# Far decays as VectorE products, three rounding buffers, and first weight casts on ScalarE, in an eight-core S4D, attention and expert layer

## The chip, the cores and the metric

One Trainium2 chip. The program runs on 8 cores that do not talk to each other: each computes 2 of the 16 batch entries. The time is the device time in microseconds (us) of the slowest core. Engines of a core: TensorE (PE, with PEld its weight loads), VectorE (DVE), ScalarE (ACT), GpSimd (POOL), and SyncE (SP), which here only issues transfers. PSUM is written by TensorE; VectorE and ScalarE read and write it.

## What is computed

Three layers, each added to its input. Cut to the core:

```python
# 1. S4D kernel: H = 128 channels, N = 64 states, 1024 lags
dtA = (-exp(inv_A_real) + 1j * A_imag) * dt[:, None]
Cc  = B * C * (exp(dtA) - 1.0) / A
V   = exp(dtA[:, :, None] * arange(1024))
h   = 2.0 * einsum('chn,hnl->chl', Cc, V).real
# 2. attention: 32 heads, ALiBi, causal
h = h + attention(layernorm(h), w_qkv, b_qkv, w_out, b_out)
# 3. dense layer + top-2 of 8 low-rank experts
h = h + ffn(layernorm(h), gate_w, base_w, base_b, lora_A, lora_B)
```

## The kernel before

**The S4D stage.** The exponent of a lag l = 64a + b is split, so that exp(dtA l) = E(a) V(b). `dec[:, b, :]` is the decay of lag b (0 to 63) for 128 channels: one ScalarE exponential of the step `sig`, scaled by b, for each b. The 128 channels are cut into 8 chunks of 16 (k = 0 to 7). For each chunk, GpSimd makes `w` (L376 twice, L380 once: products of `G` and `E` and their sum), and VectorE and ScalarE make `V`: VectorE adds the turns (`add_turns`, L489), ScalarE rounds them (`rounds`, L642), VectorE subtracts the rounded part (`wrap`, L494), ScalarE takes the sine (`sines`, L646), and VectorE multiplies it by the decay in two halves (`multiply`, L543 and L544). TensorE's `product(k)` (L765, 32 matmuls of 64 columns in the trace) combines w and V; ScalarE (`leave`, L654) and, for some chunks, VectorE (`leave_odd`, L534) copy the result to `h`. `rounds(k)` waits until the buffer of chunk k - NR has been used up by `wrap`.

**The first normalisation.** `turn_rows(0)` (L775) turns the first half of h after chunk 3, VectorE measures it (L550) and computes the factors (ten tiny instructions), ScalarE keeps a copy (`keep_rows`, L660) and normalises the even half (`normalise_even`, L664), VectorE the odd half (L576), and `turn_back(0)` (L788) turns it back. The second half of h (chunks 4 to 7) goes the same way later.

**Weights.** They come as 20 units of 1 MB (V: units 0 to 3; Q: 4; K: 5; ...). Every unit is split for fp32-precision matmuls into a high part (a cast of 128x2048) and a low part (raw minus high). GpSimd makes the low parts of `LOW_ON_POOL`, in four pieces of 512 each (L180); VectorE makes the rest in one instruction (L187). TensorE then projects (L1007): `VA.0` uses units 0 and 1, `VB.0` units 2 and 3, `VA.1` units 0 and 1 again, Q0 and Q1 unit 4, K0 and K1 unit 5. Three terms each: high x high, high x low, low x high.

**What sets the order.** Nothing is scheduled automatically. Each engine runs its instructions in the order written and waits on semaphores. After the projections come eight rounds of attention, filled with further projections, then the output projection and the last layer. ScalarE's function tables are loaded by instructions that are put ahead of the first function of another table (`ACT_TABLE_LOAD`).

Of the kernel before, what the change touches and what calls it, by code (L numbers as in the profile page):

```python
# [13 lines left out]
ACT = mybir.ActivationFunctionType  # L14
# [24 lines left out]
NM = NB // 2  # L39
NJ = 8  # L40
NI = NM // NJ
NV, NW, NR = 4, 4, 2
LEAD = 11
FIRST_COPY, ROUNDS_AT = 24, 56
POOL_SUMS = tuple(range(NCH))
SHARED = (2, 3, 6, 7)
NQ = 4
WARM_UP = 8
HS = SEQ // 2

UNIT = 2048
# [4 lines left out]
NU, NSLOT = len(UNITS), 7  # L56
FREE_SLOTS = 3
POOL_PIECE = 512
LOW_ON_POOL = [0, 2, 3, 5] + list(range(6, NU))
LOW_ON_DVE = [u for u in range(NU) if u not in LOW_ON_POOL]  # L60


# [12 lines left out]
    ([("O0", 1, 3)], [("O0", 3, 4)], [("O0", 4, 6)]),  # L75
]

ACC = ["VA.0", "VB.0", "VA.1", "Q0", "K0", "Q1"] + [name for parts in FILL for part in parts for name, a, b in part if b == ALL3]
ACC_AT = {name: k for k, name in enumerate(ACC)}

FREED_BY = dict(zip(range(NSLOT, NU - 1), ("VA.1", "VA.1", "VB.1", "VB.1", "Q1", "K1", "K3", "Q3", "K5", "Q5", "K7", "Q7")))
# [24 lines left out]
def spread(ap, dim, n):  # L106
    shape = list(ap.shape)
    shape.insert(dim, n)
    return ap.unsqueeze(dim).broadcast_to(shape)
# [47 lines left out]
def slot_of(u):  # L157
    return u % NSLOT
# [9 lines left out]
def weight_high_dve(nc, dve, M, S, u):

    k = slot_of(u)  # L170
    dve.wait_ge(S.w_in[k], 16 * (u // NSLOT + 1))
    nc.vector.tensor_copy(M.high[k][:, :], M.raw[k][:, :]).then_inc(S.w_high, 1)


def weight_low_pool(nc, pool, M, S, u):
    k = slot_of(u)
    pool.wait_ge(S.w_high, u + 1)
# [24 lines left out]
def s4d_and_norm(nc, block, M, S, banks, pack, biases, weights):  # L202
# [26 lines left out]
    dec_e = E2  # L229

    fine_at = banks[:, 6:8, :].rearrange("p b (j s) -> p (b j) s", s=SEQ)
    coarse = banks[:, 4, :].rearrange("p (i s) -> p i s", s=SEQ)

    whole_c = V[0][:, 0:NM, :].rearrange("p b s -> p (b s)").rearrange("p (i s) -> p i s", s=SEQ)
# [11 lines left out]
    sig_ready, u_ready, den_chain, f_chain = sem("sig_ready"), sem("u_ready"), sem("den_chain"), sem("f_chain")  # L246
    tanh_ready, grown_chain, k_chain, g_chain = sem("tanh_ready"), sem("grown_chain"), sem("k_chain"), sem("g_chain")
    coarse_chain, coarse_ready, fine_chain, fine_ready = sem("coarse_chain"), sem("coarse_ready"), sem("fine_chain"), sem("fine_ready")
    decayed_e, decayed = sem("decayed_e"), sem("decayed")
    e_whole, frac_e, sin_e, trig, sined = sem("e_whole"), sem("frac_e"), sem("sin_e"), sem("trig"), sem("sined")  # L250
    summed = sem("summed")
    e1_ready, swapped, e2_ready, g_ready = sem("e1_ready"), sem("swapped"), sem("e2_ready"), sem("g_ready")
# [98 lines left out]
    @block.gpsimd  # L351
    def _(pool):
        steps = [0]

        def link(ins):
            steps[0] += 1
            ins.then_inc(pchain, 1)
            pool.wait_ge(pchain, steps[0])

        nc.gpsimd.memset(M.mean_w[:, :], 1.0 / DM).then_inc(consts, 1)  # L360
        link(nc.gpsimd.memset(M.ident[:, :], 0.0))
        nc.gpsimd.affine_select(out=M.ident[:, :], in_=M.ident[:, :], compare_op=ALU.not_equal, fill=1.0,
                                base=0, pattern=[[-1, P]], channel_multiplier=1).then_inc(consts, 1)
        link(nc.gpsimd.memset(M.swap[:, :], 0.0))
        for base, entry in ((NSTATE, 1.0), (-NSTATE, -1.0)):
            link(nc.gpsimd.affine_select(out=M.swap[:, :], in_=M.swap[:, :], compare_op=ALU.not_equal, fill=entry,
                                         base=base, pattern=[[-1, P]], channel_multiplier=1))
        pool.sem_inc(consts, 1)

        pool.wait_ge(g_ready, 2)  # L370
        for k in range(NCH):
            pool.wait_ge(e2_ready, 1 + k // (NCH // 2))
            if k >= NW:
                pool.wait_ge(filled, k - NW + 1)
            for w, G, E in ((w1, G1, E1), (w2, G2, E2)):
                ins = ptt(out=w[k % NW][:, :, :, :], in0=spread(G[:, :, chunk(k)].rearrange("p c s -> p s c"), 3, NA),  # L376
                          in1=spread(E[:, :, chunk(k)].rearrange("p a s -> p s a"), 2, CB), op=ALU.mult)
            if k in POOL_SUMS:
                link(ins)
                ins = ptt(out=w1[k % NW][:, :, :, :], in0=w1[k % NW][:, :, :, :], in1=w2[k % NW][:, :, :, :], op=ALU.add)  # L380
            ins.then_inc(parts, 1)
        for u_early in (0, 2, 3):
            weight_low_pool(nc, pool, M, S, u_early)

    @block.vector
    def _(dve):
# [95 lines left out]
        def add_turns(k):  # L482
# [47 lines left out]
        def leave_odd(k):  # L530

            dve.wait_ge(filled, k + 1)
            for odd_a in range(2):
                ins = nc.vector.tensor_copy(*leaving(k, 1, odd_a))  # L534
            ins.then_inc(freed_odd, 1)

        def multiply(k):

            dve.wait_ge(sined, k + 1)
            if k >= NV:  # L540
                dve.wait_ge(filled, k - NV + 1)
            v, trig_k = V[k % NV][:, :, :], by_lag(turns(k))
            stt(v[:, NM:, :], trig_k, M.phase[:, 1:2], dec[:, NM:, chunk(k)], ALU.mult, ALU.mult)  # L543
            tt(v[:, 0:NM, :], trig_k[:, ::-1, :], dec[:, 0:NM, chunk(k)], ALU.mult).then_inc(v_ready, 1)  # L544
# [42 lines left out]
        whole_turns()  # L587
        for k in range(3):
            add_turns(k)
        weight_high_dve(nc, dve, M, S, 0)  # L590
        wrap(0)
        wrap(1)
        weight_high_dve(nc, dve, M, S, 1)
        wrap(2)
        dve.wait_ge(decayed, 1)
        multiply(0)
        add_turns(3)
        multiply(1)
        wrap(3)
# [31 lines left out]
    def _(act):  # L631
# [57 lines left out]
        for h in range(2):  # L689
            act.wait_ge(frac_e, h + 1)  # L690
            nc.scalar.activation(channels(E1, h), channels(E1, h), ACT.Sin, scale=-TWO_PI).then_inc(sin_e, 1)
        for b in range(LEAD, NB):
            ins = nc.scalar.activation(dec[:, b, :], sig[:, :], ACT.Exp, scale=float(b))
            if b == FIRST_COPY:
                e_swapped(0)
            if b == ROUNDS_AT:
                rounds(0)
                rounds(1)
        ins.then_inc(decayed, 1)
        rounds(2)  # L700
        for k in range(3):
            sines(k)
# [16 lines left out]
        normalise_even(0)  # L719
        sines(6)  # L720
        high_even(0)
        act.wait_ge(S.w_high, 2)
        weight_high(nc, act, M, S, 2)
        sines(7)
        leave(5)
# [9 lines left out]
    def _(pe):  # L735
# [61 lines left out]
            product(k)  # L797
        turn_rows(0)
        product(4)
        turn_back(0)  # L800
        product(5)


def attention_and_ffn(nc, block, M, S, banks, weights, la_gate, lora_bt, base_b, out_b, out):
# [162 lines left out]
    def _(pe):  # L967
# [177 lines left out]
        M.turn_back(1)  # L1145
        project("VB.0", 2 * DK, 2 * DK + DK // 2)
        project("VA.1", 0, DK)
        project("VB.0", 2 * DK + DK // 2, ALL3)
        project("VA.1", DK, ALL3)
        for name in ACC[3:6]:  # L1150
            project(name, 0, ALL3)
        project("K1", 0, HALF3)
# [44 lines left out]
    def _(act):  # L1197
# [41 lines left out]
        leave("VB.0")  # L1239
        leave("VA.1")  # L1240
        leave("Q0")
        nc.scalar.activation(M.spare[:, :], M.phase[:, 0:1], ACT.Exp)
        weight_high(nc, act, M, S, 6)
        leave("Q1")
        for g in range(NG):
            first, second, third = FILL[g]
            exps(g, 0)
# [281 lines left out]
```

## Time and profile before

| | us |
|---|---|
| median of 3 runs | 220.03 (219.84 to 235.39) |
| the profiled execution | 220.07 |
| its span on the slowest core, first to last instruction | 218.3 |
| spans of the eight cores | 217.0 to 218.3 |
| PE busy | 180.9 (83%) |
| POOL busy | 146.9 (67%) |
| DVE busy | 139.7 (64%) |
| ACT busy | 138.8 (64%) |

The page divides the span into 40 slices of about 5.5 us. TensorE is busy for 90% or more of nearly every slice from the twelfth on; before that (the S4D stage) it is idle for long stretches. The granted clock is in the table of stretches as a share of full speed: 1.00 is 2.4 GHz, 0.50 is 1.2 GHz.

### The profile page before, as it was taken

Reading aid. Unit: us, or ns where it says so; the run is one execution under the profiler, and the core shown is the slowest. Engines: PE = TensorE matmul, PEld = TensorE weight load, DVE = VectorE, ACT = ScalarE, POOL = GpSimd, SP = SyncE. Lnnn points to the kernel's source line nnn. Section 1 sums busy time; section 2 is a strip of 40 time slices with the busy share of each in tenths; the row PEclk is TensorE's granted clock in tenths of the full one; section 3 lists DMA queues with packets and bytes.
Section 4 is the critical chain, followed back from the end, with each engine's and each line's share of the span. In section 5 each row is a group of like instructions: output and inputs, shape, how many; then the busy total and the mean of one; then the engine's idle time right before and its main releaser. Section 6 shows DMA issues by size and latency. Waiting matters only on the chain. (4 is left out here: it accounts for less than half of the span.)

```text
span 218.3 us, 4096 instructions; the slowest of 8 cores (217.0 to 218.3 us)
## 1 busy us (share of the span) xinstructions
PE 180.9 (83%) x1409; PEld 151.2 (69%) x1409; DVE 139.7 (64%) x462; ACT 138.8 (64%) x357; POOL 146.9 (67%) x124
## 2 busy tenths in 40 slices
PE   0089540387399999999999999999989999999993
PEld 0043210377388878998898898899967788888893
DVE  4999899899996573017355687677566363872511
ACT  2299999796884493619578778958958707730000
POOL 2000069999999979997908997997997974850000
PEclk9999696569859999999999999999999999999999
DMA  6970041000009860630099950730583005000213
GB/s 128 297 263 3 0 134 59 0 3 0 0 3 261 292 221 2 225 162 0 12 297 317 311 224 0 242 150 0 198 256 133 0 3 192 0 0 3 65 32 96
DMA packets 4707, 25.00 MB, mean 115 GB/s; under 512 B 720, under 2 KB 1104, under 8 KB 2128
## 3 DMA queue, kind: packets, MB, share of 16 engines
q1 hardware_dynamic: 4688, 24.76, 35.2%
q8 instruction: 11, 0.18, 0.3%
q14 instruction: 8, 0.07, 0.1%
HBM read 23.71 MB, written 1.05 MB: 113 GB/s over the span
## 5 line engine op out<-in xcount | busy, mean ns | idle before, releaser
L180 POOL TENSOR_TENSOR w_low<-w_raw,w_high 128x512 fp32r<-128x512 f32 x72 | 95.0, 1354 | 15.3 <-ACT w_high L165 15.3
L376 POOL TENSOR_TENSOR s_w<-s_g,s_e 128x512 f32<-128x512 f32 x16 | 23.9, 1514 | 26.2 <-ACT s_e L635 26.2
L165 ACT CAST w_high<-w_raw 128x2048 fp32r<-128x2048 f32 x18 | 34.4, 1909 | 0.0
L1007 PE MATMUL banks<-x_high,w_low 128*128 128x256 f32 x128 | 33.1, 295 | 0.0
L1007 PE MATMUL banks<-x_high,w_high 128*128 128x256 f32 x128 | 31.5, 282 | 0.0
L1222 ACT ACTIVATE at_scores<-at_scores,at_minima 128x128 f32<-128x128 f32 x64 | 24.8, 391 | 6.2 <-DVE at_minima L1324 6.2
L765 PE MATMUL banks<-s_w,s_v 128*64 128x64 f32 x256 | 16.5, 301 | 11.7 <-DVE s_v L544 10.8
L1007 PEld LDWEIGHTS banks<-x_high,w_low 128*128 128x128 f32 x128 | 24.4, 190 | 1.4 <-issue 1.2
L765 PEld LDWEIGHTS banks<-s_w,s_v 128*64 128x64 f32 x256 | 15.5, 211 | 13.8 <-DVE s_v L544 13.1
L1007 PEld LDWEIGHTS banks<-x_high,w_high 128*128 128x128 f32 x128 | 24.5, 191 | 0.1
L740 PE MATMUL banks<-mean_w 128*128 128x512 f32 x16 | 9.8, 784 | 11.5 <-DVE s_r L431 11.5
L1007 PE MATMUL banks<-x_low,w_high 128*128 128x256 f32 x128 | 17.9, 283 | 0.0
L1324 DVE CUSTOM_DVE_ANT_0 at_scores<-banks,at_alibi 128x128 f32<-128x128 f32 x64 | 14.2, 287 | 4.3 <-issue 4.3
L1007 PEld LDWEIGHTS banks<-x_low,w_high 128*128 128x128 f32 x128 | 16.5, 191 | 0.0
L740 PEld LDWEIGHTS banks<-mean_w 128*128 128x128 f32 x16 | 4.0, 259 | 16.5 <-issue 16.5
L1111 PE MATMUL banks<-w_high,x_low 128*128 128x512 f32 (+1 forms) x40 | 14.2, 354 | 0.0
L1111 PE MATMUL banks<-w_high,x_high 128*128 128x512 f32 (+1 forms) x40 | 13.9, 348 | 0.0
L1111 PE MATMUL banks<-w_low,x_high 128*128 128x512 f32 (+1 forms) x40 | 13.9, 347 | 0.0
L1222 ACT ACTIVATION_READ_ACCUMULATOR at_scores<-at_scores,at_minima 128x1 f32 x64 | 12.1, 189 | 0.0
L654 ACT COPY h<-banks 64x128 f32<-64x128 f32 x24 | 9.3, 389 | 4.0 <-PE banks L765 3.8
L1071 PE MATMUL banks<-w_high,att_low 128*128 128x512 f32 x32 | 11.4, 413 | 0.0
L1341 DVE COPY at_probsT<-banks 128x512 f32<-128x512 f32 x16 | 10.2, 680 | 1.8 <-PE banks L1035 1.8
(209 smaller groups left out, 418.7 us busy)
## 6 DMA issues: line engine op xcount, KB each, us to landing
w_raw<-weights SPq DMA_DIRECT2D x20, 1024.0 KB, 8.1
out<-ff_result SPq DMA_DIRECT2D x6, 128.0 KB, 2.4
ff_lora_a_gate<-la_gate SPq DMA_DIRECT2D x1, 544.0 KB, 8.4
at_out_b<-out_b SPq DMA_DIRECT2D x1, 512.0 KB, 5.4
ff_base_b<-base_b SPq DMA_DIRECT2D x1, 512.0 KB, 6.6
ff_lora_b<-lora_bt SPq DMA_DIRECT2D x1, 512.0 KB, 10.5
s_pack<-pack SPq DMA_DIRECT2D x1, 448.0 KB, 5.8
out<-ff_result SPq DMA_DIRECT2D x4, 64.0 KB, 2.0
```

The costliest lines, as they stand in the source:

```text
L165: nc.scalar.copy(M.high[k][:, :], M.raw[k][:, :]).then_inc(S.w_high, 1)
L180: ins = nc.gpsimd.tensor_tensor(out=M.low[k][:, piece], in0=M.raw[k][:, piece], in1=M.high[k][:, piece].bitcast(F32), op=ALU.subtract)
L376: ins = ptt(out=w[k % NW][:, :, :, :], in0=spread(G[:, :, chunk(k)].rearrange("p c s -> p s c"), 3, NA), in1=spread(E[:, :, chunk(k)].rear ...
L654: ins = nc.scalar.copy(*leaving(k, odd_s, odd_a))
L740: nc.tensor.matmul(banks[:, 3, :], M.mean_w[:, :], spread(M.mean_w[:, :], 1, 4), start=True, stop=True)
L765: ins = nc.tensor.matmul(out_at(k)[e * NB:(e + 1) * NB, q, :, :], V[k % NV][:, :, 2 * q + e], spread(cols_w, 1, 2), start=True, stop=True, ...
L1007: ins = nc.tensor.matmul(*operands, start=(m == 0), stop=(m == ALL3 - 1))
L1071: ins = nc.tensor.matmul(banks[:, O_BANK[c, o], :], x[:, d, tok(c)], w[:, d % (DK // 2) * OH:(d % (DK // 2) + 1) * OH], start=(d == 0 and ...
L1111: ins = nc.tensor.matmul(banks[:, bank, 0:b - a], x[:, d, tok(c)], w[:, d % (DK // 2) * OH + a:d % (DK // 2) * OH + b], start=(d == 0 and ...
L1222: ins = nc.scalar.activation(sc[c][:, h, :], sc[c][:, h, :], ACT.Exp, scale=-1.0, bias=mn[:, c, h:h + 1], accum_out=sm[:, c, h:h + 1])
L1324: ins = nc.vector.tensor_tensor_reduce(out=sc[c][:, h, :], in0=banks[:, S_BANK[h], tok(c)], in1=nb[g % 2][:, h, :], scale=-QK_SCALE, scala ...
L1341: nc.vector.tensor_copy(pt[c][:, :, :].rearrange("p (b h) q -> p b (h q)", b=2), banks[:, S_BANK[2 * c]:S_BANK[2 * c] + 2, TOK:2 * TOK]).t ...
```

## The change

1. **Far decays as products.** ScalarE computes exp(b sig) only for b up to 47, and exp(48 sig) once, into PSUM bank 2 (`dec_far`). VectorE makes the last 16 decays as `dec[0:16] * dec_far`, one product of 128x2048.
2. **Three rounding buffers** (`NR` 2 to 3), and `rounds(0)` to `rounds(2)` stand together behind the exponentials.
3. **Casts of units 0 and 1** move from VectorE to ScalarE: unit 0 behind `rounds(6)`, unit 1 ahead of unit 2. `multiply(0)` now stands ahead of `wrap(2)`.
4. **Low half of unit 3** moves from GpSimd to VectorE, behind unit 1's and ahead of `leave_odd(6)`.
5. **Constant products.** TensorE runs three matmuls of constants (`KEPT_BUSY`) between `product(4)` and `turn_back(0)`, into bank 2; nobody reads them.
6. **Order of projections.** Both first terms of `VA.1` stand ahead of the rest of `VB.0`, and Q1 ahead of K0; ScalarE copies Q1 out ahead of its table load and the cast of unit 6.

```diff
-NV, NW, NR = 4, 4, 2
+NV, NW, NR = 4, 4, 3
-FIRST_COPY, ROUNDS_AT = 24, 56
+FIRST_COPY, MULTIPLIED = 24, 16
-LOW_ON_POOL = [0, 2, 3, 5] + list(range(6, NU))
+LOW_ON_POOL = [0, 2, 5] + list(range(6, NU))
-ACC = ["VA.0", "VB.0", "VA.1", "Q0", "K0", "Q1"] + ...
+ACC = ["VA.0", "VB.0", "VA.1", "Q0", "Q1", "K0"] + ...
+    dec_far = banks[:, 2, 0:SEQ]
...
+        def decay_far():
+            dve.wait_ge(decayed, 1)
+            tt(dec[:, NB - MULTIPLIED:, :], dec[:, 0:MULTIPLIED, :], spread(dec_far, 1, MULTIPLIED), ALU.mult).then_inc(multiplied, 1)
...
-        weight_high_dve(nc, dve, M, S, 0)
+        decay_far()
         wrap(0)
         wrap(1)
-        weight_high_dve(nc, dve, M, S, 1)
+        dve.wait_ge(multiplied, 1)
+        multiply(0)
         wrap(2)
-        dve.wait_ge(decayed, 1)
-        multiply(0)
...
         weight_low_dve(nc, dve, M, S, 1)
+        weight_low_dve(nc, dve, M, S, 3)
...
-        for b in range(LEAD, NB):
-            ins = nc.scalar.activation(dec[:, b, :], sig[:, :], ACT.Exp, scale=float(b))
+        for b in range(LEAD, NB - MULTIPLIED):
+            nc.scalar.activation(dec[:, b, :], sig[:, :], ACT.Exp, scale=float(b))
             if b == FIRST_COPY:
                 e_swapped(0)
-            if b == ROUNDS_AT:
-                rounds(0)
-                rounds(1)
-        ins.then_inc(decayed, 1)
+        nc.scalar.activation(dec_far, sig[:, :], ACT.Exp, scale=float(NB - MULTIPLIED)).then_inc(decayed, 1)
+        rounds(0)
+        rounds(1)
         rounds(2)
...
         rounds(6)
+        weight_high(nc, act, M, S, 0)
         keep_rows(0, 0)
...
-        act.wait_ge(S.w_high, 2)
+        weight_high(nc, act, M, S, 1)
         weight_high(nc, act, M, S, 2)
...
         product(4)
+        for n in range(KEPT_BUSY):
+            nc.tensor.matmul(banks[:, OUT_BANK[1], :], M.mean_w[:, :], spread(M.mean_w[:, :], 1, 4), start=True, stop=True)
         turn_back(0)
...
         project("VA.1", 0, DK)
+        project("VA.1", DK, 2 * DK)
         project("VB.0", 2 * DK + DK // 2, ALL3)
-        project("VA.1", DK, ALL3)
+        project("VA.1", 2 * DK, ALL3)
```

ScalarE's order where the exponentials end, before (from the copy of E to the first sines; `s_decay` is `dec`, `s_rounded` the rounding buffers, `banks` PSUM):

```order
L635 COPY s_e_136<-banks 128x16x64
L693 ACTIVATE s_decay<-s_r_112 128x128 x32
L642 ACTIVATE s_rounded_143<-banks,round_and_quarter 128x512
L642 ACTIVATE s_rounded_144<-banks,round_and_quarter 128x512
L693 ACTIVATE s_decay<-s_r_112 128x128 x7
L642 ACTIVATE s_rounded_143<-banks,round_and_quarter 128x512
L646 ACT_TABLE_LOAD
L646 ACTIVATE banks<-banks 128x512 x3
```

The same place in the changed kernel:

```order
L634 COPY s_e_136<-banks 128x16x64
L692 ACTIVATE s_decay<-s_r_112 128x128 x23
L695 ACTIVATE banks<-s_r_112 128x128
L641 ACTIVATE s_rounded_143<-banks,round_and_quarter 128x512
L641 ACTIVATE s_rounded_144<-banks,round_and_quarter 128x512
L641 ACTIVATE s_rounded_145<-banks,round_and_quarter 128x512
L645 ACT_TABLE_LOAD
L645 ACTIVATE banks<-banks 128x512 x3
```

Behind the copy, 39 exponentials became 24, and the third rounding has a buffer of its own.

VectorE's order at the same time, before (from the sums of the first three chunks to the second `multiply`; `w_high` is the high part of a weight unit, `s_v` is V):

```order
L489 TENSOR_TENSOR banks<-banks,s_fine_turns 128x512 x3
L172 CAST w_high_69<-w_raw_67 128x2048
L494 SCALAR_TENSOR_TENSOR banks<-s_rounded_143,banks 128x512
L494 SCALAR_TENSOR_TENSOR banks<-s_rounded_144,banks 128x512
L172 CAST w_high_72<-w_raw_70 128x2048
L494 SCALAR_TENSOR_TENSOR banks<-s_rounded_143,banks 128x512
L543 SCALAR_TENSOR_TENSOR s_v_139<-banks,phases,s_decay 128x512
L544 TENSOR_TENSOR s_v_139<-banks,s_decay 128x512
```

And in the changed kernel:

```order
L483 TENSOR_TENSOR banks<-banks,s_fine_turns 128x512 x3
L488 TENSOR_TENSOR s_decay<-s_decay,banks 128x2048
L493 SCALAR_TENSOR_TENSOR banks<-s_rounded_143,banks 128x512
L493 SCALAR_TENSOR_TENSOR banks<-s_rounded_144,banks 128x512
L542 SCALAR_TENSOR_TENSOR s_v_139<-banks,phases,s_decay 128x512
L543 TENSOR_TENSOR s_v_139<-banks,s_decay 128x512
L493 SCALAR_TENSOR_TENSOR banks<-s_rounded_145,banks 128x512
```

The two casts are gone, the product of the far decays is in, and the first V comes ahead of the third `wrap`.

## Rows read from the trace of the kernel before

**Rows 1.** The page's first line, then stretches: length, busy time by engine, clock
```profile
span 218.3 us, 4096 instructions; the slowest of 8 cores (217.0 to 218.3 us)
...
100.00:130.00 30.00, 29.46 (x288) 26.50 (x288) 17.50 (x85) 22.27 (x71) 22.62 (x20) 1.00 0.65 211
```

**Rows 2.** Timeline of PE, 41 to 82 us: start, length, instruction, idle before
```profile
46.57 4.28 PE L765 MATMUL banks<-s_w,s_v 128*64 128x64 f32 x64 [0.64 <-ACT h L654]
51.94 1.07 PE L775 MATMUL banks<-ident,h 128*128 128x128 f32 x8 [1.09 <-DVE h L534]
53.12 2.08 PE L765 MATMUL banks<-s_w,s_v 128*64 128x64 f32 x32
58.54 1.97 PE L788 MATMUL banks<-ident,ln_rows 128*128 128x128 f32 x8 [3.35 <-ACT ln_rows L664]
60.44 2.10 PE L765 MATMUL banks<-s_w,s_v 128*64 128x64 f32 x32
62.47 3.15 PE L1007 MATMUL banks<-w_high,x_high 128*128 128x512 f32 x8
65.46 2.00 PE L1007 MATMUL banks<-w_high,x_low 128*128 128x512 f32 x8
67.39 3.96 PE L765 MATMUL banks<-s_w,s_v 128*64 128x64 f32 x64
...
73.23 1.03 PE L775 MATMUL banks<-ident,h 128*128 128x128 f32 x8
...
78.33 1.09 PE L788 MATMUL banks<-ident,ln_rows 128*128 128x128 f32 x8 [0.42 <-ACT ln_rows L664]
```

**Rows 3.** Stretches of 2 us; granted clock is the third number from the end
```profile
56.00:58.00 2.00, 0.00 (x0) 0.00 (x0) 1.75 (x8) 1.94 (x6) 1.92 (x3) 0.98 0.00 0
58.00:60.00 2.00, 1.46 (x7) 1.46 (x8) 2.00 (x4) 1.38 (x3) 2.00 (x2) 0.50 0.00 0
...
64.00:66.00 2.00, 2.00 (x9) 1.60 (x8) 2.00 (x4) 1.95 (x4) 2.00 (x3) 0.81 0.07 16
```

**Rows 4.** Timeline of ACT, where the exponentials end
```profile
28.66 6.50 ACT L693 ACTIVATE s_decay<-s_r 128x128 f32<-128x128 f32 x32
35.06 1.25 ACT L642 ACTIVATE s_rounded<-banks,round_and_quarter 128x512 f32<-128x512 f32 x2
...
38.29 1.28 ACT L646 ACT_TABLE_LOAD   x1
```

**Rows 5.** Timeline of DVE at the same time
```profile
32.21 1.90 DVE L489 TENSOR_TENSOR banks<-banks,s_fine_turns 128x512 f32<-128x512 f32 x3
...
40.29 0.75 DVE L543 SCALAR_TENSOR_TENSOR s_v<-banks,phases,s_decay 128x512 f32<-128x512 f32 x1 [0.66 <-ACT banks L646]
```

**Rows 6.** Timeline of DVE, 65 to 75 us
```profile
65.47 2.49 DVE L187 TENSOR_TENSOR w_low<-w_raw,w_high 128x2048 fp32r<-128x2048 f32 x1
71.40 0.87 DVE L534 COPY h<-banks 64x128 f32<-64x128 f32 x2 [0.95 <-PE banks L765]
```

**Rows 7.** Timeline of POOL: w of the second and fourth chunk, then the low parts
```profile
32.93 3.68 POOL L376 TENSOR_TENSOR s_w<-s_g,s_e 128x512 f32<-128x512 f32 x2
...
42.90 2.80 POOL L376 TENSOR_TENSOR s_w<-s_g,s_e 128x512 f32<-128x512 f32 x2
...
63.25 17.06 POOL L180 TENSOR_TENSOR w_low<-w_raw,w_high 128x512 fp32r<-128x512 f32 x12
```

**Rows 8.** Timeline of ACT, 51 to 67 us
```profile
54.53 1.18 ACT L660 COPY ff_h<-banks 128x512 f32<-128x512 f32 x2 [1.70 <-DVE ln_bn L550]
...
57.71 0.78 ACT L664 ACTIVATE ln_rows<-banks,ln_scale 128x512 f32<-128x512 f32 x1
...
65.17 1.91 ACT L165 CAST w_high<-w_raw 128x2048 fp32r<-128x2048 f32 x1
```

**Rows 9.** Timeline of PE: fp32 products of 512 columns, at half and at full clock
```profile
24.09 3.51 PE L746 MATMUL banks<-s_e,swap 128*128 128x512 f32 x4 [2.79 <-DVE s_e L500]
...
28.91 1.96 PE L746 MATMUL banks<-s_e,swap 128*128 128x512 f32 x4 [1.31 <-ACT s_e L635]
```

More of the change, by code:

```diff
@@ L47 @@
 NQ = 4
-WARM_UP = 8
+WARM_UP, KEPT_BUSY = 8, 3
 HS = SEQ // 2
@@ L76 @@
 ]
-ACC = ["VA.0", "VB.0", "VA.1", "Q0", "K0", "Q1"] + [name for parts in FILL for part in parts for name, a, b in part if b == ALL3]
+ACC = ["VA.0", "VB.0", "VA.1", "Q0", "Q1", "K0"] + [name for parts in FILL for part in parts for name, a, b in part if b == ALL3]
 ACC_AT = {name: k for k, name in enumerate(ACC)}
@@ L165, in weight_high @@
     nc.scalar.copy(M.high[k][:, :], M.raw[k][:, :]).then_inc(S.w_high, 1)
[L168 to L172, printed above, removed]
 def weight_low_pool(nc, pool, M, S, u):
@@ L248, in s4d_and_norm @@
     coarse_chain, coarse_ready, fine_chain, fine_ready = sem("coarse_chain"), sem("coarse_ready"), sem("fine_chain"), sem("fine_ready")
-    decayed_e, decayed = sem("decayed_e"), sem("decayed")
+    decayed_e, decayed, multiplied = sem("decayed_e"), sem("decayed"), sem("multiplied")
     e_whole, frac_e, sin_e, trig, sined = sem("e_whole"), sem("frac_e"), sem("sin_e"), sem("trig"), sem("sined")
@@ L381, in _ @@
             ins.then_inc(parts, 1)
-        for u_early in (0, 2, 3):
+        for u_early in (0, 2):
             weight_low_pool(nc, pool, M, S, u_early)
@@ L1241, in _ @@
         leave("Q0")
+        leave("Q1")
         nc.scalar.activation(M.spare[:, :], M.phase[:, 0:1], ACT.Exp)
         weight_high(nc, act, M, S, 6)
-        leave("Q1")
         for g in range(NG):
```

## The prediction

> **What bounds the kernel now.** I read the stretches first. Between 100 and 130 us TensorE is busy for 29.46 of 30 us at full clock, and the stretches behind it look alike [rows 1]. What is left of idle time there lies between its own steps, and the change does not touch it. So a gain must come from TensorE entering this unbroken work earlier, and will then be carried to the end unless some partner is late.
>
> Next the timeline of TensorE before that [rows 2]. Its products begin only when the first V has been multiplied. Then it is driven by its partners: `product(2)` at 46.57 waited for ScalarE's copy of h, `turn_rows(0)` at 51.94 for VectorE's, `turn_back(0)` at 58.54 came after 3.35 us of idle time on ScalarE's normalisation. From 58.54 on the queue is full, with one more wait of 0.42 us at 78.33. So the stage up to about 60 us is bound by the alternation of VectorE and ScalarE, and the rest by TensorE.
>
> The clock table adds a cost [rows 3]. TensorE stops at about 55.2 (53.12 and 2.08, [rows 2]), the granted clock is 0.98 in 56 to 58 and 0.50 (1.2 GHz) in 58 to 60, and still rising in 64 to 66 (0.81, back to 2.4 GHz). Two rows of the same eight matmuls show what that costs: 62.47 to 65.46 is 2.99 us at mostly half clock, 65.46 to 67.39 is 1.93 us. The eight transposes at 58.54 occupy 1.90 us to the next start; those at 78.33 take 1.09.
>
> **The front: exponentials and first V.** 32 exponentials take 6.50 us, 0.203 each [rows 4]. In the new order 24 follow the copy, from 28.66 to 33.5. Three roundings at 0.6 (a pair takes 1.25) end at 35.3, the table load (1.28) at 36.6. Its row starts at 38.29 directly behind the rounding, so I take it that the load does not wait for `wrap`; the order has it ahead of the waiting sine.
> VectorE ends its three sums at 34.1 [rows 5], so `decay_far` finds its exponentials ready. No row shows this product. The nearest is the low half of a unit, also 2048 elements from two inputs, 2.49 us [rows 6]; from below, four times the pitch of a 512-element sum (1.90 / 3) is 2.5 as well. Taking away each instruction's fixed part can save at most a few tenths. I take 2.3, so it ends at 36.4; the bounds 2.2 and 2.5 move it little. Two wraps (like a sum, 0.63 each) end at 37.6, the first sine (starting after the first wrap, about 0.6) at the same time. `multiply(0)` then starts at 37.65 instead of 40.29 [rows 5]: **2.6 us earlier**.
>
> **The alternation.** `wrap(2)` now stands behind `multiply(0)`, 0.6 us that the second V must wait: it comes 2.0 earlier. ScalarE's second copy of E, its fourth sine and its first copies of h move with it, so `product(2)` starts near 44.7 (before 46.57) and its end is at 46.8, with `product(3)` behind it, 1.9 earlier. GpSimd must have the fourth w by then. It had it at 42.90 + 2.80 + 1.3 = 47.0 [rows 7], which would cost 0.3. But its pair of products took 3.68 us beside a VectorE cast and 2.80 otherwise [rows 7]; two such pairs met a cast, and both casts are gone. I take 1.8 back, so the fourth w is ready at 45.2 and the eighth at about 61.5. If `decay_far` held GpSimd up in the same way, all this would be 1 to 2 us later: 0.3 us at `product(3)` and little behind it. It reads one operand from PSUM, as the sums at 32.21 do, and these ran beside GpSimd's first pairs.
> The Trainium skill (GPSIMD Engine Reference, Key points) says that GpSimd shares its SBUF interfaces with VectorE and contends with instructions in a 2-port mode or with two SBUF inputs. By that rule `decay_far`, with one SBUF input, is free, but the new low half of unit 3 is not; the sum below charges the latter from rows.
> The third buffer lets ScalarE round without waiting for a wrap; I give it nothing of its own. `turn_rows(0)` starts at about 50.15, 1.8 earlier. VectorE's measuring and factors follow at the same distance and end at 55.5.
>
> **ScalarE's first cast spills.** Before, ScalarE sat idle 1.70 us ahead of `keep_rows` at 54.53 [rows 8]. The cast of unit 0 (1.91, [rows 8]) goes there. From the sixth sine at 49.65: sine 0.65, rounding 0.65, cast 1.9, `keep_rows` 1.2, rounding 0.6, four copies of h 1.5 end at 56.15. VectorE's factors have been ready since 55.5. So ScalarE sets `normalise_even` at 56.15 instead of 57.71: of 1.8 us, 0.25 is given back. `turn_back(0)` starts at 57.0 (before 58.54).
>
> **The constant products.** Three matmuls of 512 fp32 columns are six records (the trace shows two for each such product in the program). Four records of this shape took 3.51 us at 24.09, where the clock was low, and 1.96 us at 28.91, where it was up [rows 9]; taking off what the last one overhangs, 0.86 or 0.43 to 0.49 each. That is 2.6 us in all, from 53.4 to 56.0, inside the gap that ends at 57.0. The gap left is 1.0 us, against 3.35 before, and the old gap had begun at 55.2 with the clock still up nearly to 58 [rows 3]. So the clock stays up: the transposes take 0.85 to 1.1, but `product(5)` waits for its V at 58.3 (VectorE's chain, 1.8 earlier), so most of that is not gained. `product(5)` starts at 58.35, 2.1 earlier than 60.44, and `VA.0` at 60.4. Its first eight matmuls take 1.93 instead of 2.99: another 1.05. `product(6)` starts near 64.3 against 67.39: **3.1 us earlier**.
>
> **The low half on VectorE takes some back.** Unit 1's cast, then unit 2's, then `sines(7)` run on ScalarE from 58.1: the sine starts at about 61.9, the copies of chunk 5 end at 64.0, unit 3's cast at 65.9 (before 65.17 + 1.91 = 67.1). VectorE's last V ends at 63.8, low half 1 at 66.2, low half 3 (again 2.3) at 68.5. `leave_odd(6)` and `leave_odd(7)`, two pairs of 0.9, run to 70.2; before, the second of them waited for TensorE at 71.40 [rows 6]. `turn_rows(1)` starts at 70.35. TensorE would be there at 70.15, so VectorE costs 0.2 to 0.5. Before it started at 73.0 to 73.23 [rows 2]: **2.65 us earlier**.
> Behind that, keeping rows, unit 4's cast, `normalise_even(1)` and `turn_back(1)` are the same instructions at the same distances. GpSimd makes low half 0 and 2 from 61.5. Twelve pieces took 17.06 with one VectorE low half beside them [rows 7]; eight pieces are 10.1 plus twice 2, done at 75.6. Unit 2's is wanted at 76.6, behind `turn_back(1)` at 75.7. It fits by 1 us. Unit 3's low half is now ready long before its use. With Q1 ahead of K0, unit 5's low half has 3 us more; TensorE's total work in the reordered projections is the same, and `scores(0)` still has half of K1 in front of it to hide VectorE's copy of K0. These edits I cost at nothing. ScalarE's cast of unit 6 stands behind the copy of Q1 and comes at about the same time as before, with some 3 us to spare before GpSimd takes it.
>
> **The sum.** 1.8 (alternation) + 0.3 (chunk 5's V instead of slow transposes) + 1.05 (clock) - 0.5 (VectorE behind low half 3) = 2.65 us off 218.3 [rows 1]. The profiled execution took 220.07 and the median is 220.03, so about **217.4 us**, 1.2% less. Under 2% counts as no change here, about what a measurement of this kernel can tell.
>
> **The rivals.**
> *A: half clock before the constant products.* V comes earlier but sparser; if the clock has not risen by 53.4, the six records take 5.1 us and hold `turn_back(0)` until 58.5, as before. TensorE is then busy without a break, so the clock rises before `VA.0`, and some 1.0 to 1.5 us remain: 218.7. For it: small products raise the clock slowly. Against: it had been up for a while by 56.
> *B: the front gives half.* If the table load waits for the wrap, `multiply(0)` starts at 38.9: 1.3 lost at first, of which slack on ScalarE recovers a little: 218.4.
> *C: the gain is used up by 100 us*, a transfer or GpSimd's low halves setting the pace: low half 2 late by 1 to 2 us, unit 4 or 5 late because their transfers still wait for the eighth w (61.5 instead of 63.3, 1.8 earlier rather than 2.65): 219.3 to 220.
> *D, the other side: the clock.* If it stays at half through `VA.0` and the products behind it, every us of such work costs 0.5. From 58.5 it must stay low beyond 65 to lose anything against before; until 70 it gives 220 + 2.5 = 222.5. It decides when the constant products run at half clock and the sparse work behind them does not lift it. Nothing in the rows speaks for it but the slow rise.
> *E: more.* If ScalarE and VectorE interleave better than my chain, low half 3 hides wholly and `keep_rows` is not held up: 216.3; over 2% would need 4.4 us, which no step offers.
>
> **How the numbers follow.** Forecast 0.58, A 0.12, B 0.08, C 0.08, D 0.05, E 0.09. The range 215.9 to 219.2 takes forecast, A, B and E and leaves out D and most of C. Faster by over 2% (below 215.6) 0.07; slower by over 2% (above 224.4) 0.02; the rest 0.91.
>
> **What would show it.** `multiply(0)` at 37.7 (38.9 says B); `decay_far` at 2.2 to 2.5 us with GpSimd's pairs at 2.8; `turn_rows(0)` at 50.2; six records of 0.43 between 53.4 and 56 and a clock of 1.00 up to 66 (records of 0.86 say A); `turn_back(0)` at 57.0 on ScalarE; VectorE as releaser of `turn_rows(1)` at 70.4; `turn_back(1)` at 75.7; TensorE's idle time behind 100 us unchanged. It is wrong if TensorE waits anew between 76 and 100 us.

## The result and the profile after

The changed kernel takes 218.06 us (median of 4, 217.96 to 218.25). Its ratio to the kernel before is 0.992, with a 95% interval of 0.989 to 0.994: 0.8% less, where 217.4 us (1.2% less) was forecast. It lies inside the range and inside "within 2%". Some executions, two of the first four of the kernel before among them, took 233.8 to 236.1 us with one die or both at a lower granted clock; no figure below uses them.

| | before | after |
|---|---|---|
| the profiled execution, us | 220.07 | 218.13 |
| its span on the slowest core | 218.3 | 216.4 |
| spans of the eight cores | 217.0 to 218.3 | 215.6 to 216.4 |
| PE, DVE, ACT, POOL busy | 180.9, 139.7, 138.8, 146.9 | 183.7, 142.1, 139.2, 141.9 |

TensorE's busy time holds 2.8 us of constant products, and a low half has gone from GpSimd to VectorE. The span lost 1.9 us; the steps of the prediction said 2.65. The timeline of TensorE after the change, to be laid beside [rows 2]:

```profile
44.28 4.22 PE L764 MATMUL banks<-s_w,s_v 128*64 128x64 f32 x64 [0.69 <-ACT h L653]
49.64 1.06 PE L774 MATMUL banks<-ident,h 128*128 128x128 f32 x8 [1.13 <-DVE h L533]
...
52.84 2.84 PE L800 MATMUL banks<-mean_w 128*128 128x512 f32 x6
56.26 1.09 PE L787 MATMUL banks<-ident,ln_rows 128*128 128x128 f32 x8 [0.58 <-ACT ln_rows L663]
57.81 2.09 PE L764 MATMUL banks<-s_w,s_v 128*64 128x64 f32 x32 [0.46 <-DVE s_v L543]
59.83 2.11 PE L1008 MATMUL banks<-w_high,x_high 128*128 128x512 f32 x8
61.79 1.99 PE L1008 MATMUL banks<-w_high,x_low 128*128 128x512 f32 x8
63.70 3.94 PE L764 MATMUL banks<-s_w,s_v 128*64 128x64 f32 x64
...
71.27 1.06 PE L774 MATMUL banks<-ident,h 128*128 128x128 f32 x8 [1.58 <-DVE h L533]
...
76.39 1.09 PE L787 MATMUL banks<-ident,ln_rows 128*128 128x128 f32 x8 [0.37 <-ACT ln_rows L663]
```

Read down the starts. `product(2)` is 2.3 us earlier than before (46.57 to 44.28), `turn_rows(0)` 2.3, `turn_back(0)` 2.3, `product(6)` 3.7 (67.39 to 63.70). Then `turn_rows(1)` is only 2.0 earlier (73.23 to 71.27), after a wait of 1.58 us for VectorE that was not there before, and `turn_back(1)` 1.9 (78.33 to 76.39), which is what the span gained: from `turn_back(1)` to the end it is 140.0 us before and after (139.9 to 140.1 on all sixteen cores). So on this core 3.7 us were won by 64 us, and 1.8 of them lost again within 8 us. The clock, against [rows 3], and the stretch of [rows 1]:

```profile
53.00:56.00 3.00, 2.68 (x6) 0.90 (x6) 2.65 (x12) 2.94 (x7) 3.00 (x3) 1.00 0.00 0
56.00:58.00 2.00, 1.28 (x12) 1.05 (x12) 2.00 (x4) 1.67 (x4) 1.92 (x3) 1.00 0.00 0
...
64.00:66.00 2.00, 2.00 (x40) 2.00 (x38) 2.00 (x1) 1.36 (x2) 2.00 (x1) 1.00 0.91 319
100.00:130.00 30.00, 29.46 (x295) 26.87 (x294) 18.27 (x87) 22.25 (x64) 22.23 (x20) 1.00 0.65 211
```

It is 1.00, the 2.4 GHz level, in every stretch from 45 to 72 us, and the unbroken part behind 100 us is as it was: 29.46 us busy of 30. ScalarE at the end of the exponentials (before: [rows 4]), and its first cast, which was put into the idle time of [rows 8]:

```profile
28.81 4.70 ACT L692 ACTIVATE s_decay<-s_r 128x128 f32<-128x128 f32 x23
...
33.61 1.81 ACT L641 ACTIVATE s_rounded<-banks,round_and_quarter 128x512 f32<-128x512 f32 x3
35.44 1.28 ACT L645 ACT_TABLE_LOAD   x1
36.93 1.18 ACT L645 ACTIVATE banks<-banks 128x512 f32<-128x512 f32 x2 [0.20 <-DVE banks L493]
...
50.39 1.90 ACT L165 CAST w_high<-w_raw 128x2048 fp32r<-128x2048 f32 x1
...
55.43 0.78 ACT L663 ACTIVATE ln_rows<-banks,ln_scale 128x512 f32<-128x512 f32 x1
```

VectorE, to be laid beside [rows 5] and [rows 6]:

```profile
34.01 2.28 DVE L488 TENSOR_TENSOR s_decay<-s_decay,banks 128x2048 f32<-128x2048 f32 x1
...
37.63 0.75 DVE L542 SCALAR_TENSOR_TENSOR s_v<-banks,phases,s_decay 128x512 f32<-128x512 f32 x1
...
63.01 6.41 DVE L180 TENSOR_TENSOR w_low<-w_raw,w_high 128x2048 fp32r<-128x2048 f32 x2
69.44 1.57 DVE L533 COPY h<-banks 64x128 f32<-64x128 f32 x4
...
79.32 2.28 DVE L180 TENSOR_TENSOR w_low<-w_raw,w_high 128x2048 fp32r<-128x2048 f32 x1
```

Here is the loss: two low halves take 6.41 us, where I had 2.4 and 2.3, and the copies that `turn_rows(1)` needs stand behind them. The same instruction takes 2.28 at 79.32. GpSimd, beside [rows 7]:

```profile
33.11 2.70 POOL L370 TENSOR_TENSOR s_w<-s_g,s_e 128x512 f32<-128x512 f32 x2
...
61.40 14.12 POOL L173 TENSOR_TENSOR w_low<-w_raw,w_high 128x512 fp32r<-128x512 f32 x8
79.95 6.55 POOL L173 TENSOR_TENSOR w_low<-w_raw,w_high 128x512 fp32r<-128x512 f32 x4 [4.42 <-ACT w_high L165]
```

Its pair is back from 3.68 to 2.70, and its first two low halves end at 75.5. Narrower windows of both timelines show single instructions:

```profile
63.01 3.10 DVE L180 TENSOR_TENSOR w_low<-w_raw,w_high 128x2048 fp32r<-128x2048 f32 x1
...
63.90 3.36 POOL L173 TENSOR_TENSOR w_low<-w_raw,w_high 128x512 fp32r<-128x512 f32 x1
...
66.03 3.38 DVE L180 TENSOR_TENSOR w_low<-w_raw,w_high 128x2048 fp32r<-128x2048 f32 x1
...
67.22 3.32 POOL L173 TENSOR_TENSOR w_low<-w_raw,w_high 128x512 fp32r<-128x512 f32 x1
```

GpSimd's other pieces take about 1.3. Read the starts as the moments at which an instruction was ready, not at which it got to work. A low half of 2.2 us that first lets the running piece end (63.01 to 63.9: 0.9; 66.03 to 67.2: 1.2), and a piece of 1.3 that then lets the low half end (about 2.1), give all four figures.

### The profile page after: what moved, and what is told of

The parts are those of the page before. It is cut to its first block and busy times, and to the rows that moved or that the text cites. A ratio compares the mean times of both kernels' runs of the same rounds, so it can differ in the third digit from the quotient of the medians.

```text
span 216.4 us, 4089 instructions; the slowest of 8 cores (215.6 to 216.4 us)
## 1 busy us (share of the span) xinstructions
PE 183.7 (85%) x1415; PEld 150.9 (70%) x1415; DVE 142.1 (66%) x462; ACT 139.2 (64%) x344; POOL 141.9 (66%) x120
## 3 DMA queue, kind: packets, MB, share of 16 engines
HBM read 23.71 MB, written 1.05 MB: 114 GB/s over the span
## 5 line engine op out<-in xcount | busy, mean ns | idle before, releaser
L173 POOL TENSOR_TENSOR w_low<-w_raw,w_high 128x512 fp32r<-128x512 f32 x68 | 92.0, 1391 | 18.1 <-ACT w_high L165 18.1
L370 POOL TENSOR_TENSOR s_w<-s_g,s_e 128x512 f32<-128x512 f32 x16 | 21.8, 1386 | 26.4 <-ACT s_e L634 26.4
L165 ACT CAST w_high<-w_raw 128x2048 fp32r<-128x2048 f32 x20 | 38.0, 1907 | 0.0
L1008 PE MATMUL banks<-x_high,w_high 128*128 128x256 f32 x128 | 31.5, 282 | 0.0
L1316 DVE TENSOR_SCALAR at_kT<-banks,biases 128x128 f32<-128x128 f32 x16 | 4.8, 344 | 11.9 <-PE banks L1008 11.9
```

The source lines that it names most:

```text
L173: ins = nc.gpsimd.tensor_tensor(out=M.low[k][:, piece], in0=M.raw[k][:, piece], in1=M.high[k][:, piece].bitcast(F32), op=ALU.subtract)
L1008: ins = nc.tensor.matmul(*operands, start=(m == 0), stop=(m == ALL3 - 1))
L1316: ins = ts(by_sequence(kT[:, g % 2, :])[:, h, :, :], by_half(banks[:, ACC_AT[name] % 2, 0:TOK])[:, h, :, :], bias(BK, g), None, ALU.add)
```

## The experiments

The theory: VectorE's low halves and GpSimd's pieces exclude each other, an instruction at a time, so unit 3's low half on VectorE costs TensorE 1.9 us at `turn_rows(1)`. Rivals: the gain would be absorbed behind `product(6)` whoever makes that low half; or the steps ahead of it are worth less than they look. All ratios are to the kernel before on the same chip, with 95% intervals; differences in us are between medians, partly of two chips (the kernel before: 219.8 to 220.0 on them). For distances inside a profile I count from the start of the first sums (32.21 in both profiles above), as this start itself differs from core to core.

**Unit 3's low half back on GpSimd**, all else as changed.

```diff
-LOW_ON_POOL = [0, 2, 5] + list(range(6, NU))
+LOW_ON_POOL = [0, 2, 3, 5] + list(range(6, NU))
...
-        for u_early in (0, 2):
+        for u_early in (0, 2, 3):
...
-        weight_low_dve(nc, dve, M, S, 3)
```

> The changed kernel with the low half of unit 3 back on GpSimd (behind units 0 and 2). Theory P (VectorE and GpSimd exclude each other when both read two SBUF inputs, so VectorE's two low halves took 6.41 us instead of 4.6, and they set turn_rows(1) at 71.27): turn_rows(1) starts at about 69.6, when the first half of VB.0 is through, nothing behind it waits for GpSimd (low half 3 ready at about 78.6, wanted at about 80), and the kernel takes 218.1 - 1.7 = 216.4 us. Rival R (the gain is absorbed elsewhere, ScalarE's cast of unit 3 or the transfers of units 4 and 5 setting the pace): turn_rows(1) moves, but turn_back(1) stays near 76.4, and the time stays at 218.0 to 218.3.

Measured: 216.26 us, ratio 0.984 (0.983 to 0.985), from four executions at 216.2 to 216.5; a fifth took 219.73 and is taken up below. TensorE:

```profile
63.48 3.97 PE L763 MATMUL banks<-s_w,s_v 128*64 128x64 f32 x64
67.37 2.12 PE L1007 MATMUL banks<-w_high,x_high 128*128 128x512 f32 x8
69.33 1.03 PE L773 MATMUL banks<-ident,h 128*128 128x128 f32 x8
...
74.43 1.09 PE L786 MATMUL banks<-ident,ln_rows 128*128 128x128 f32 x8 [0.42 <-ACT ln_rows L662]
```

`product(6)` starts as in the changed kernel; `turn_rows(1)` has no wait and comes at 69.33 instead of 71.27, `turn_back(1)` at 74.43 instead of 76.39. All the rest is worth 3.6 us, and the step of low half 3 takes 1.8 of them back. That the gain is absorbed elsewhere is refuted.

**GpSimd held back until both low halves of VectorE are done.**

```diff
+        pool.wait_ge(S.w_low_d, 2)
         for u_early in (0, 2):
```

> The changed kernel, but GpSimd starts its low halves only when VectorE has made both of its own. Theory P: VectorE's two low halves take 2.3 us each (4.6 instead of 6.41), turn_rows(1) starts at about 69.6, and GpSimd, running from 67.6 to 77.7, is then about 2 us late for unit 2, so the total hardly moves (218.0 to 218.5). Rival (2048 fp32 elements with a wait on ScalarE's cast cost that much in any case): they still take 6.2 to 6.4 us.

Measured: one execution, 220.26 us. VectorE's and GpSimd's rows, from two timelines of one core:

```profile
63.15 4.48 DVE L180 TENSOR_TENSOR w_low<-w_raw,w_high 128x2048 fp32r<-128x2048 f32 x2
...
67.71 9.99 POOL L173 TENSOR_TENSOR w_low<-w_raw,w_high 128x512 fp32r<-128x512 f32 x8 [6.28 <-DVE w_low L180]
```

Each low half takes 2.24 and eight pieces 9.99 (1.25 each), alone; 6.41 and 14.12 when they overlap. The mechanism is shown. The total missed by some 2 us: that low half 2 would be late was in the expectation, what the wait does to the clock was not. TensorE waits, and on this core, the slowest, more follows:

```profile
69.69 1.04 PE L775 MATMUL banks<-ident,h 128*128 128x128 f32 x8
...
77.76 1.59 PE L1009 MATMUL banks<-w_low,x_high 128*128 128x512 f32 x4 [1.89 <-POOL w_low L173]
79.14 3.22 PE L1009 MATMUL banks<-w_high,x_high 128*128 128x512 f32 x8
82.20 2.00 PE L1009 MATMUL banks<-w_high,x_low 128*128 128x512 f32 x8
```

The eight matmuls of 1.98 us took 3.22: the clock was 1.00 in 76 to 78 and 0.59 in 78 to 80. On core 0, after a wait of 1.86, it stayed at 1.00. The spans show the split: 216.3 to 216.4 on four cores, as was expected, and 218.0 to 218.5 on the four others.

**GpSimd's early pieces of 256 instead of 512**, in the changed kernel.

```diff
-            weight_low_pool(nc, pool, M, S, u_early)
+            weight_low_pool(nc, pool, M, S, u_early, 256)
```

(the helper got the size of its pieces as a parameter, 512 for all later units)

> The changed kernel with GpSimd's low halves of units 0 and 2 cut into pieces of 256 instead of 512. If each VectorE low half first waits for the end of the GpSimd piece that is running (up to 1.3 us), the waits halve: the pair takes 5.2 to 5.7 us instead of 6.41, and turn_rows(1) starts 0.7 to 1.2 us earlier, 218.1 - 0.9 = 217.2. If the pair is slow for another reason (shared bandwidth, the same data volume): still 6.2 to 6.4 us and 218.1.

Measured: 218.01 us, ratio 0.990 (0.987 to 0.992). Rows of VectorE, GpSimd and TensorE:

```profile
63.62 5.19 DVE L180 TENSOR_TENSOR w_low<-w_raw,w_high 128x2048 fp32r<-128x2048 f32 x2
...
61.78 15.23 POOL L173 TENSOR_TENSOR w_low<-w_raw,w_high 128x256 fp32r<-128x256 f32 x16
...
77.07 1.21 PE L1008 MATMUL banks<-w_low,x_high 128*128 128x512 f32 x4
```

With a shorter piece to wait for, the pair went from 6.41 to 5.19 and TensorE's wait from 1.58 to 0.38. The time hardly followed: its interval overlaps that of the changed kernel, where 217.2 was expected. The rows show where it went. From the first sums to `turn_back(1)` all eight cores take 43.0 to 43.2 us, against 44.0 to 44.2 in the changed kernel: the forecast 0.9 is there. But sixteen short pieces take 15.23 us instead of 14.12, low half 2 is done at 77.0, and TensorE starts on it 1.24 us behind `turn_back(1)` (75.83) instead of 0.84; from `turn_back(1)` to the end it is now 140.4 to 140.5 us instead of 140.0. What is left, 0.6 us, does not show in this execution's time, as the first sums of its slowest core began 0.6 us later than those of the changed kernel's (32.79).

**Low half 3 behind the copies**, on VectorE.

```diff
-        weight_low_dve(nc, dve, M, S, 3)
         leave_odd(6)
         leave_odd(7)
+        weight_low_dve(nc, dve, M, S, 3)
```

> The changed kernel with VectorE's low half of unit 3 behind leave_odd(6) and leave_odd(7), so that turn_rows(1) does not wait for it but measure(1) does. turn_rows(1) starts at 69.6; the low half runs from 68.5 to about 71.2, measuring starts 0.9 us later than it could, and turn_back(1) with it: 218.1 - 1.0 = 217.1. Rival (it costs the same wherever it stands in this chain): 218.1.

Measured: 219.65 us, ratio 0.999 (0.997 to 1.000), a miss by 2.5 us. The wait only moved, as the rival had it. `turn_rows(1)` has none, but VectorE measures late (71.70 after a low half of 3.06) and TensorE waits for the normalisation instead: from the first sums to `turn_back(1)` it is 44.0 to 44.1 us, as in the changed kernel. The core with the longest span:

```profile
76.15 1.68 PE L787 MATMUL banks<-ident,ln_rows 128*128 128x128 f32 x8 [1.94 <-ACT ln_rows L663]
77.48 2.06 PE L1008 MATMUL banks<-w_low,x_high 128*128 128x512 f32 x4
79.33 2.28 PE L1008 MATMUL banks<-w_high,x_high 128*128 128x512 f32 x8
```

On core 0, after 1.88 us of the same wait, the three groups took 1.09, 1.18 and 1.98. So behind the same gap core 1 lost 1.6 us more by the end of these groups; the spans are 215.8 to 216.7 on four cores and 217.2 to 217.8 on the others. I had priced the wait too low, and the clock behind it not at all.

**The first experiment once more**, since one of its 5 executions had taken 219.73.

> e1_low3_gpsimd again, beside the changed kernel on one chip: 1.7 to 1.9 us less than the changed kernel, 216.3.

Measured: 10 executions, five at 216.4 to 217.0 and five at 219.1 to 220.5. Over the seven up to 219.5 the ratio is 0.988 (0.984 to 0.992), over all ten it is 0.992, that of the changed kernel. In the profiled one (219.12) seven cores have spans of 214.1 to 214.7 and core 4 has 217.4. Its rows, of VectorE, GpSimd and TensorE:

```profile
77.41 8.00 DVE L180 TENSOR_TENSOR w_low<-w_raw,w_high 128x2048 fp32r<-128x2048 f32 x1
...
61.20 22.07 POOL L173 TENSOR_TENSOR w_low<-w_raw,w_high 128x512 fp32r<-128x512 f32 x16
...
85.56 0.36 PE L1007 MATMUL banks<-x_high,w_low 128*128 128x256 f32 x1 [2.71 <-DVE w_low L180]
```

On core 1 of the same execution:

```profile
77.58 2.87 DVE L180 TENSOR_TENSOR w_low<-w_raw,w_high 128x2048 fp32r<-128x2048 f32 x1
...
61.23 24.11 POOL L173 TENSOR_TENSOR w_low<-w_raw,w_high 128x512 fp32r<-128x512 f32 x16
```

On core 4 VectorE's low half of unit 4 lasted until 85.4, 2.1 us after GpSimd's unbroken row of 16 pieces had ended at 83.3; the pieces meanwhile took 1.27 to 1.30 each, as if alone. So VectorE got no turn between them. TensorE then waited 2.71 us. On core 1 VectorE got its turn (one piece took 3.35). In the changed kernel GpSimd is idle from 75.5 to 79.95, and this low half (79.32) took 2.28. Over its 15 executions the variant's mean is 217.8 us, against 218.1 for the changed kernel. The step that costs 1.8 us thus also takes that danger away. The other variants fit: in the profile of the first experiment, of this one and of the old order of projections GpSimd's row of 16 pieces is unbroken on all eight cores, and 8 of their 22 executions are long; in the changed kernel, without the constant products, with small pieces, with the front undone and with two rounding buffers GpSimd pauses 1.8 us or more ahead of unit 4, and none of 33 lies more than 1.1 us above the fastest of its kernel. (Low half 3 on GpSimd without the constant products stands between: the row is unbroken on two cores of eight, and none of 4 is long.) That the other long executions have the cause seen in the one is likely by this, not shown.

**The constant products taken away**, first in the variant with low half 3 on GpSimd, then in the changed kernel.

```diff
-WARM_UP, KEPT_BUSY = 8, 3
+WARM_UP, KEPT_BUSY = 8, 0
```

> As e1_low3_gpsimd, and without the three constant products. If these keep the clock up and TensorE is the bound there: the clock falls in the gap before turn_back(0), the first eight matmuls of VA.0 take about 1 us more, slow transposes add some 0.3, and the kernel is 1.0 to 1.5 us slower than e1, about 217.6. If the clock would have stayed up anyway, or VectorE is the bound: equal to e1.

> The changed kernel without the three constant products. Theory P: TensorE comes to turn_rows(1) 1.1 to 1.4 us later, but it idled 1.58 us there behind VectorE, so nothing is lost: 218.0 to 218.3, although the clock falls. Rival (the constant products are worth the same 1.3 us in every version): 219.4.

Measured: 217.47 us (ratio 0.990, 0.988 to 0.991), 1.2 us above the variant with them (its four executions without a long one); and 218.28 us (0.993, 0.992 to 0.994), 0.2 above the changed kernel. TensorE in the second:

```profile
56.37 1.97 PE L787 MATMUL banks<-ident,ln_rows 128*128 128x128 f32 x8 [3.34 <-ACT ln_rows L663]
...
60.34 2.26 PE L1008 MATMUL banks<-w_high,x_high 128*128 128x512 f32 x8
...
71.41 1.06 PE L774 MATMUL banks<-ident,h 128*128 128x128 f32 x8 [1.05 <-DVE h L533]
```

The gap of 3.34 us is back, the transposes take 1.97 instead of 1.09, and `product(6)` comes 0.65 later. But `turn_rows(1)` waits for VectorE and moves by 0.14 only: the slack behind the low halves hides the clock's cost. Counted from the first sums, `product(6)` is 0.3 to 1.5 us later on the eight cores and `turn_rows(1)` on none of them by more than 0.1; on two of them TensorE's wait there is used up. The products do what they are for; in this kernel they have little to act on.

**The constant products alone, in the kernel before.**

```diff
+        for n in range(3):
+            nc.tensor.matmul(banks[:, OUT_BANK[1], :], M.mean_w[:, :], spread(M.mean_w[:, :], 1, 4), start=True, stop=True)
         turn_back(0)
```

> The kernel before with nothing but the three constant products added between product(4) and turn_back(0). If they keep the clock up: transposes done by 59.5, product(5) at 60.1 (its V is ready then), the first eight matmuls of VA.0 1.0 us shorter, so product(6) 1.3 to 1.4 us earlier than 67.39; low half 3 on GpSimd (80.3) is then wanted at 80.6 and just fits. Time 219.8 - 1.3 = 218.5. If they only move the wait: 219.8.

Measured: 219.02 us, ratio 0.996 (0.995 to 0.998), 0.8 us less by the ratio and 1.0 by the medians. I had expected 1.3. `product(5)` still waits 0.46 for its V, so the faster transposes are not won, as the prediction had it for the changed kernel. And 1.3 was read from one core. From the first sums to `product(6)` the eight cores of the kernel before take 33.9 to 35.2 us: the granted clock in 64 to 66 us is 0.81 on core 4, which I had read, and 1.00 on core 5. With the products all eight take 33.8 to 34.0. So what they are worth differs from core to core.

**The front undone**: low half 3 on GpSimd, all exponentials on ScalarE.

```diff
-        decay_far()
         wrap(0)
         wrap(1)
-        dve.wait_ge(multiplied, 1)
+        dve.wait_ge(decayed, 1)
         multiply(0)
...
-        for b in range(LEAD, NB - MULTIPLIED):
+        for b in range(LEAD, NB):
...
-        nc.scalar.activation(dec_far, sig[:, :], ACT.Exp, scale=float(NB - MULTIPLIED)).then_inc(decayed, 1)
+        ins.then_inc(decayed, 1)
```

> As e1_low3_gpsimd, but ScalarE makes all decays up to b = 63 again and VectorE multiplies none (everything else as in e1). Fifteen exponentials at 0.203 us more put the end of the exponentials at 36.8, the table load behind three roundings ends at 39.9, multiply(0) at 40.5 instead of 37.6. If the front binds the chain: nearly all of 2.9 us is lost, 216.3 + 2.6 = 218.9. If slack behind it hides it (GpSimd's w or ScalarE's cast): under 217.5.

Measured: 219.39 us, ratio 0.998 (0.997 to 0.999), 3.1 us worse than with the far decays as products. VectorE:

```profile
40.98 0.75 DVE L542 SCALAR_TENSOR_TENSOR s_v<-banks,phases,s_decay 128x512 f32<-128x512 f32 x1 [1.83 <-ACT banks L643]
```

Its `multiply(0)` waits 1.83 us for the sine. The first sums stand at 32.89 on this core, not 32.21; counted from them, `multiply(0)` is 2.7 us later than in the changed kernel, and `turn_back(1)` 2.7 to 3.0 later than in the first experiment. The front carries through in full.

**Two rounding buffers**, low half 3 on GpSimd.

```diff
-NV, NW, NR = 4, 4, 3
+NV, NW, NR = 4, 4, 2
```

> As e1_low3_gpsimd with two rounding buffers. The third rounding then waits for the first wrap (36.85), the table load behind it ends at 38.9 and multiply(0) starts at 39.5 instead of 37.6. I had given the third buffer nothing of its own; if it is a condition of the front, this costs 1.5 to 1.9 us (217.8 to 218.2), if not, nothing (216.3).

Measured: 218.91 us, ratio 0.995 (0.994 to 0.997), 2.6 us worse. ScalarE:

```profile
37.10 0.69 ACT L640 ACTIVATE s_rounded<-banks,round_and_quarter 128x512 f32<-128x512 f32 x1 [2.28 <-DVE banks L493]
37.80 1.28 ACT L644 ACT_TABLE_LOAD   x1
39.10 1.07 ACT L644 ACTIVATE banks<-banks 128x512 f32<-128x512 f32 x2
```

The third rounding waits 2.28 us for the first `wrap`, which itself stands behind `decay_far`, and the table load and all sines stand behind it: 37.80 instead of 35.44. I had expected 1.5 to 1.9 us. Counted from the first sums, `multiply(0)` (39.80) is 2.1 us later and `turn_back(1)` 2.1 to 2.2, so the rest of the 2.6 is in the spread of the start. Without the buffer most of the front's 3.1 us is gone.

**The old order of projections**, low half 3 on GpSimd.

```diff
-        project("VA.1", DK, 2 * DK)
         project("VB.0", 2 * DK + DK // 2, ALL3)
-        project("VA.1", 2 * DK, ALL3)
+        project("VA.1", DK, ALL3)
```

(and K0 ahead of Q1, with the copy of Q1 back in its place)

> As e1_low3_gpsimd, with the projections and ScalarE's copies in the old order (VB.0's rest ahead of the second term of VA.1, K0 ahead of Q1). Low half 3 is ready on GpSimd at 78.2 and now wanted at 78.1; low half 5 is ready at 85.3 and now wanted at 85.5. So 0.1 to 0.5 us lost, 216.3 to 216.8. Rival: the new order is worth 1 us or more, because GpSimd is late for both.

Measured: 217.02 us, ratio 0.990 (0.986 to 0.994). Its interval reaches that of the repeated variant (0.984 to 0.992), and two of its seven executions are of the long kind, so the times don't settle it. The profiles show a little: from `turn_back(1)` to the end the eight cores take 140.0 to 140.3 us, against 139.9 to 140.1 in the first experiment. The order is worth one to two tenths there.

**The changed kernel again.**

> The changed kernel, unaltered, to stand beside the others of this call: 218.1 (0.9916 of the kernel before in its first measurement).

Measured: 218.74 us, a single execution, 0.5 us above the highest of the first four. It adds little.

## Why the prediction was right and wrong

Step by step, the prediction's sum against the same points of the two profiles:

| | forecast | measured |
|---|---|---|
| alternation and chunk 5's V, up to `product(5)` (60.44 to 57.81) | 1.8 + 0.3 | 2.6 |
| clock, up to `product(6)` (67.39 to 63.70) | 1.05 | 1.1 |
| VectorE behind low half 3, up to `turn_rows(1)` (73.23 to 71.27) | -0.5 | -1.7 |
| together | 2.65 | 2.0 |

- **The step that failed is the last term**, "Low half 3 (again 2.3)" and with it "VectorE costs 0.2 to 0.5". The two low halves took 3.1 and 3.4 us, 6.41 instead of 4.7, and TensorE waited 1.58 us. I charged the collision to GpSimd alone ("eight pieces are 10.1 plus twice 2", which held: 75.5), and priced VectorE's part after a row of 2.49, where it had waited little. Both sides pay: VectorE the rest of the running piece, GpSimd the whole low half. The Trainium skill (SBUF — State Buffer, Terms) says of the port pair that VectorE and GpSimd share that it is "exclusive, held for the full instruction"; the runs with GpSimd held back (2.24 and 1.25 us each) and with pieces half as long (5.19 instead of 6.41) agree.
- **The total looks better than its terms.** The last term missed by 1.2 us; the first two brought 0.5 more than forecast and hid that much of it. That was luck, and 0.7 us of miss was left. (The start of 70.35 was counted from 73.0; from the row at 73.23 the same 2.65 gives 70.6.)
- **What bounds the kernel** held: gains up to 78 us were carried to the end, with the stretch behind 100 us as before.
- **The front** held: `decay_far` 2.28 us (2.3 taken), table load not held by the wrap, `multiply(0)` at 37.63 (37.65 forecast).
- **"I give it nothing of its own", of the third buffer, was wrong as a price.** The chain I wrote down, three roundings one behind the other, was only possible with it; the run with two shows 2.6 us, 2.1 of them in its rows. The sum was not hurt, as the chain had it inside. Rounding used to stand among the exponentials, where its wait was covered; the move made the buffer necessary.
- **The alternation** gave 2.3 instead of 1.8 at `turn_rows(0)`: `wrap(2)` behind `multiply(0)` held up the second V by 0.4 (42.38 to 40.09, 2.3 earlier) and not by the 0.6 forecast, and the 0.2 taken off behind it did not come.
- **GpSimd's 1.8 us back** held: pairs of 2.70 to 2.80, low halves from 61.40 (61.5 forecast). A product with one PSUM operand does not hold GpSimd up.
- **The cast of unit 0** was to give 0.25 back and gave nothing: `normalise_even` is 2.28 us earlier (57.71 to 55.43), as `turn_rows(0)` is. It does start 0.37 behind VectorE's factors (55.06), but that was 0.35 before (57.36), behind the same copies of h.
- **The clock** held: six records from 52.84, 1.00 to 66 us, 1.96 from the start of `VA.0` to the next instead of 2.99. `product(6)` came 3.7 us earlier, 3.1 forecast; but [rows 2] are of a core on which the clock had cost more than on most. Counted from the first sums, the eight cores before took 33.9 to 35.2 us and now all take 31.5.
- **The reordered projections**, costed at nothing: one to two tenths by the profiles.
- None of the rivals came, and none of them was the collision that cost 1.7 us. A needed a half clock at 53, where it was 1.00; B a load that waits, and it came at 35.44, directly behind the roundings; C a new wait between 76 and 100 us, but low half 2 was in time (75.5); D a clock that stays low; E a low half that hides wholly.

## What to carry to other kernels

Price a VectorE instruction with two SBUF inputs beside GpSimd work as its own time plus what is left of GpSimd's running piece, price GpSimd's next piece as its own plus the whole VectorE instruction, and do this for each one that stands ahead of something TensorE wants. Leave GpSimd a pause there: with none, VectorE was once kept out for 5.9 us. Before a gain further up is counted, ask who is next in line: here the constant products, worth 1.2 us with low half 3 on GpSimd, were worth 0.2, as VectorE behind them was late anyway. And do not judge such a variant by its median over a few executions: look at every execution and every core, and count inside a profile from a common mark.

## What the runs showed of the hardware that I had not expected

- **No turn between pieces.** VectorE waited 5.9 us (8.00 less 2.1) while GpSimd ran piece after piece; on the seven other cores of the same execution it took 2.8 to 2.9 us.
- **A gap of 1.9 us can drop the clock.** In the runs with GpSimd held back and with low half 3 behind the copies, TensorE was without work for 1.82 to 2.12 us. It went on at 1.00 on eight cores and fell on the eight others (0.50 to 0.70 in 78 to 80 us), at the same place of the same program and after gaps of the same lengths; the latter lost about 1.6 us more. In the kernel before, 3.35 us had dropped it.
- **How long the clock stays low differs too.** In the kernel before, after the same gap, the way to `product(6)` differed by 1.3 us between the cores of one execution.
- **The start is not fixed.** The first sums stood at 31.5 to 33.0 us on the cores of these profiles, so rows of two profiles were compared from such a mark.
